# Six layer normalisations of a decoder: the squared channel halves are added on VectorE before one variance product

### Which function is being tuned?

```python
def _layernorm(x, axis=-1, eps=1e-05):
    m = jnp.mean(x, axis=axis, keepdims=True)
    v = jnp.var(x, axis=axis, keepdims=True)
    return (x - m) / jnp.sqrt(v + eps)
```

### What does the change do?

In all six normalisations VectorE adds the second half of the squares to the first, in place (`squares`), between the centring of the next tile and the scaling of an earlier one. TensorE then makes one variance product per tile from the sum, and waits for the addition (`both_done`) in place of ScalarE's squaring.

```diff
--- before.py
+++ after.py
@@ -112,6 +112,7 @@
     ps_var = [st.ps(f"var{k}") for k in range(3)]
     sum_done, mean_done, cen_done, sq_done, var_done = (
         st.sem(n) for n in ("sum_done", "mean_done", "cen_done", "sq_done", "var_done"))
+    both_done = st.sem("both_done")
     ln_done, rs_done, norm_done, stored = (st.sem(n) for n in ("ln_done", "rs_done", "norm_done", "stored"))
     x_here = [st.sem(f"x_here{t}") for t in range(NT)] if x_in is not None else None
     cols = [slice(t * W, (t + 1) * W) for t in range(NT)]
@@ -141,12 +142,10 @@
                 mm.then_inc(mean_done, 1)
 
             def var(t):
-                pe.wait_ge(sq_done, t + 1)
+                pe.wait_ge(both_done, t + 1)
                 if t >= 3:
                     pe.wait_ge(ln_done, t - 2)
-                for c in range(C):
-                    mm = pe.matmul(ps_var[t % 3][:], mean_w[:], sq[:, t % 2, c, :], start=c == 0, stop=c == C - 1)
-                mm.then_inc(var_done, 1)
+                pe.matmul(ps_var[t % 3][:], mean_w[:], sq[:, t % 2, 0, :], start=True, stop=True).then_inc(var_done, 1)
 
             for t in range(NT + 1):
                 if t < NT:
@@ -161,6 +160,10 @@
                 dve.tensor_tensor(xf[:, :, cols[t]], xf[:, :, cols[t]],
                                   ps_mean[t % 3][:].unsqueeze(1).to_broadcast([P, C, W]), ALU.subtract).then_inc(cen_done, 1)
 
+            def squares(t):
+                dve.wait_ge(sq_done, t + 1)
+                dve.tensor_tensor(sq[:, t % 2, 0, :], sq[:, t % 2, 0, :], sq[:, t % 2, 1, :], ALU.add).then_inc(both_done, 1)
+
             def scale(t):
                 dve.wait_ge(rs_done, t + 1)
                 dve.wait_ge(cen_done, t + 1)
@@ -170,6 +173,8 @@
             for t in range(NT + LAG):
                 if t < NT:
                     centre(t)
+                if 1 <= t <= NT:
+                    squares(t - 1)
                 if t >= LAG:
                     scale(t - LAG)
 
```

### What does the profiler show before the change?

The page is one execution under the profiler, slowest core; times in us unless marked ns, Lnnn a source line. Parts: engine busy times, 40 slices in busy tenths (PEclk is TensorE's granted clock), DMA queues, the critical chain, the costliest instruction groups (busy, mean ns, idle before and its releaser), DMA issues. The chain is left out here.

```text
span 4753.0 us, 64240 instructions
## 1 busy us (share of the span) xinstructions
PE 3844.5 (81%) x19294; PEld 2535.6 (53%) x19310; DVE 3196.3 (67%) x7347; ACT 2036.9 (43%) x4483; POOL 501.5 (11%) x695
## 2 busy tenths in 40 slices
PE   6566666666666637778989999899998999999999
PEld 3344444454454434344655555434445777777776
DVE  4999999999999993876767777634445333333333
ACT  5344444444444412775655556565653111111112
POOL 1111111111111111211000001101110000000000
PEclk7566666666666657999999999899999999999999
DMA  0000000000000001000000000000003000000001
GB/s 21 7 8 9 7 10 7 8 7 8 10 7 8 7 7 44 28 22 10 1 2 1 1 1 1 23 0 0 0 0 133 9 9 10 1 10 9 9 5 67
DMA packets 53045, 62.69 MB, mean 13 GB/s; under 512 B 6319, under 2 KB 34657, under 8 KB 52016
## 3 DMA queue, kind: packets, MB, share of 16 engines
q1 hardware_dynamic: 50672, 58.53, 3.7%
q0 software_dynamic: 1024, 0.28, 0.2%
q10 hardware_dynamic: 1088, 0.84, 0.1%
HBM read 42.83 MB, written 16.25 MB: 12 GB/s over the span
## 5 line engine op out<-in xcount | busy, mean ns | idle before, releaser
L2707 DVE TENSOR_TENSOR mesa_far_products<-mesa_far_products 128x128 f32<-128x128 f32 (+22 forms) x656 | 399.6, 609 | 3.3
L2699 DVE TENSOR_TENSOR mesa_far_products<-mesa_U 128x1760 f32<-128x1760 f32 (+3 forms) x224 | 401.5, 1793 | 0.0
L1840 DVE TENSOR_REDUCE nsa_top<-nsa_scores 128x4 f32<-128x256 f32 (+2 forms) x384 | 181.6, 528 | 111.4 <-PE nsa_scores L1521 93.2
L2148 PE MATMUL mesa_bank<-mesa_identity,mesa_k_beta 128*128 128x128 f32 x64 | 21.2, 434 | 281.4 <-ACT mesa_solution L2298 281.4
L2190 PE MATMUL mesa_bank<-mesa_v,mesa_weights 128*128 128x16 f32 x1024 | 186.6, 325 | 73.9 <-DVE mesa_weights L2636 55.6
L2190 PEld LDWEIGHTS mesa_bank<-mesa_v,mesa_weights 128*128 128x128 f32 x1024 | 184.7, 274 | 110.5 <-DVE mesa_weights L2636 84.0
L2139 PE MATMUL mesa_bank<-mesa_kk,all_x 128*128 128x136 f32 x1024 | 206.0, 362 | 42.1 <-issue 34.2
L2350 ACT ACTIVATE all_x<-mesa_bank 128x512 f32<-128x512 f32 x128 | 76.0, 597 | 364.0 <-DVE mesa_weights L2636 338.2
L2123 PE MATMUL mesa_bank<-mesa_log_f_upto,mesa_after 128*128 128x512 f32 x256 | 225.6, 979 | 6.1 <-ACT all_x L2350 5.2
L2139 PEld LDWEIGHTS mesa_bank<-mesa_kk,all_x 128*128 128x128 f32 x1024 | 186.8, 261 | 61.8 <-issue 59.5
L509 ACT ACTIVATE ffn_hidden_b<-ffn_hidden_b,ffn_row_scales 128x256 f32<-128x256 f32 x128 | 65.0, 507 | 327.4 <-DVE ffn_hidden_b L567 327.4
(11 more groups left out here) (493 smaller groups left out, 9669.7 us busy)
## 6 DMA issues: line engine op xcount, KB each, us to landing
x_out<-all_x SPq DMA_DIRECT2D x16, 512.0 KB, 6.5
all_x<-x_out SPq DMA_DIRECT2D x15, 512.0 KB, 7.8
mesa_x_chunk<-in_x SPq DMA_DIRECT2D x32, 128.0 KB, 2.5
mesa_x_residual<-in_x SPq DMA_DIRECT2D x32, 128.0 KB, 2.5
x_out<-mesa_wo_out SPq DMA_DIRECT2D x32, 128.0 KB, 2.2
x_out<-ffn_x_tile SPq DMA_DIRECT2D x7, 512.0 KB, 3.1
ffn_h_w<-in_h1T SPq DMA_DIRECT2D x3, 1024.0 KB, 11.4
ffn_h_w<-in_h2T SPq DMA_DIRECT2D x3, 1024.0 KB, 15.3
```

Source lines behind the costliest of these rows:

```text
L1840: dve.tensor_reduce(mx[:, u, r, :], S_[:, :, cols], AX.X, ALU.max).then_inc(s["max_done"], 1)
L2699: a = step(dve.tensor_tensor(far_p[:, 0:rows * size, :].rearrange("p (i j) s -> p i j s", i=rows), U[:, 0:rows, r:DH + 1, :], U[:, r, 0:ro ...
L2707: a = step(dve.tensor_tensor(far_p[:, 0:half * size, :], far_p[:, 0:half * size, :], far_p[:, (left - half) * size:left * size, :], ALU.add))
```

### How long did it take before?

| what | before |
|---|---|
| time, median of 3 runs | 4756.27 us (4756.09 to 4760.13) |
| profiled execution: its own time, its span | 4754.84 us, 4753.0 us |
| mean granted TensorE clock over the span | 0.848 |
| TensorE, VectorE, ScalarE, GpSimd busy | 81%, 67%, 43%, 11% of the span |
| first to last start of the eight centrings (L161), in each of the six normalisations | 18.3 us |
| 4726 to 4742 us (inside ln1c): TensorE, VectorE, ScalarE, GpSimd busy | 16.00, 12.58, 13.13, 5.42 us of 16 |
| variance products (L148), each normalisation | 32 passes, 15.5 us busy |

### What did the forecast say?

Prediction: TensorE paces the normalisations, and a closed loop with VectorE lengthens tiles to 3.89 us. Adding 7.2 us per normalisation, 43 for six, gives 4756 + 43 = 4799; 2 us for the clock makes 4801 us, range 4786 to 4828.

### Faster or slower?

Run time went up by 1.9%.

The changed kernel takes 4849.91 us (median of 4 runs, 4846.3 to 4852.18) against 4758.2 us for the kernel before on the same chip: ratio 1.0191, 95% interval 1.0177 to 1.0204. It is 92 us slower, about twice what was forecast.

The account below looks back on a forecast made before the run.

Parts of the forecast that it names:

- the loop: In the normalisations, centring, addition, variance and mean wait on each other in turn; five of seven intervals grow by 1.28 us.
- the clock: TensorE's granted clock in the normalisations, called the open point, with TensorE about 44% busy; 2 us were added for it.
- The direction: Whole kernel: slower was given a chance of 0.96, same 0.02 and faster 0.02.
- the ring: TensorE's and VectorE's queues in a normalisation: centring to next centring takes 3.89 us in place of about 2.61.
- The hand-over from the addition to the variance product: From VectorE to TensorE in each looped tile: 0.06 us of the 3.89.
- the prediction's sum: Growth of 7.2 us per normalisation, 43 us for six, before the 2 us for clock trouble.
- a kernel without the loop: Normalisations if only the loop were absent: VectorE's 3.1 us per tile would give about 4775 us; no chance stated.
- a clock that is low throughout: TensorE at 1.2 GHz throughout: about 1.9 us more per looped tile, some 60 us, giving 4860 us; no chance stated.
- The addition's price: VectorE's addition of 128x512 f32 in each tile: 0.69 us, as recorded elsewhere in this kernel.
- a tile that VectorE alone limits: A normalisation tile paced by VectorE's work including the addition: 3.1 us.
- The tail: End of each normalisation: grows by some 0.5 us, as the last addition stands behind a scaling.

### Why was the prediction wrong: the loop was right, the clock was all but left out of the sum?

**The direction and the ring: right.** The prediction said that the centring of tile t+1 would wait for a mean product that stands behind the variance product of tile t-1, which waits for an addition queued behind the centring of tile t, 3.89 us in place of 2.61. The profile after shows this chain, each step released by the one before: the variance product waited 1.96 us for the addition, and each centring waited for the mean product. The hand-over from the addition to the variance product, 0.06 us in the sum without a row that showed it, was 0.06. With TensorE's clock held up by two products that nobody reads, each turn took 3.94 us and the kernel 4808 us, 49 us above the kernel before; the prediction's sum was 43. With the mean product one place ahead in TensorE's queue and nothing else changed, it took 4782 us, where the prediction gave about 4775 for a kernel without the loop.

**The clock: the step that failed.** The prediction saw that TensorE would be busy about 44% of the time, quoted one stretch at a granted clock of 0.66 and another at 1.00 at about the same share, and then put 2 us into the sum for it. It was worth 42 us: 4850 us with the change alone, 4808 us with two products per tile that nobody reads put into TensorE's wait. They end before the addition does and so lengthen nothing; what differs in the loop is the length of TensorE's products, at a granted clock of 0.70 and 1.00 in the last normalisation. In the changed kernel a turn took 4.65 or 5.57 us in alternation. The prediction named 60 us for a clock that is low throughout, which was a fair bound; the measured loss lies between it and the 2 us, and nearer to the bound.

Neither stretch that the prediction quoted resembled the loop. The one at 1.00 was 7 us at the end of a normalisation in which TensorE had just been busy for 16 us of 16. The one at 0.66, 40 us long, holds two long waits of TensorE and not one in every few microseconds (waits in 260 to 300 us of the kernel before: what for, us in total, times, longest):

```profile
PE mesa_bank L2148 <- ACT mesa_solution L2298: 12.0, 1, 12.0
PE mesa_bank L2207 <- POOL mesa_o_normed L2526: 8.9, 1, 8.9
```

That its 0.66 came near the measured 0.67 to 0.70 shows no likeness. With about the same busy share and 0.66 in one stretch, 1.00 in the other, the share alone could not decide; 2 us in the sum had no row behind them.

The Trainium skill, page "TensorE: Matmul & The Clock Gate", section "HAM oscillation — how this bites in real kernels", describes a matmul kernel in which TensorE waits about 3 to 5 us for a DMA in every turn of its loop, and every turn starts again at the lower clock. This trace agrees in part: in the last normalisation the lower clock comes back in every steady turn (a mean product of about 1.75 us instead of 1.02), but behind a wait of 1.96 us, and only every second turn begins at it (variance products of 1.13 and 2.07 us in alternation).

**The addition's price: sized from records, a little too high for the room, right for the ring.** The prediction took 0.69 us from another stage. In the changed kernel the records show 0.68 to 0.76. In the ring the whole record counts, as TensorE waits for its end. On a full VectorE it costs 0.60 us, start to next start: with the same addition beside the old kernel, its sum read by nobody, a tile took 2.87 us, where the prediction gave 3.1 us for a tile that VectorE alone limits, and the kernel 4762.5 us, a ratio of 1.0005 (0.9995 to 1.0015). VectorE's room by itself thus makes 3 us of the 92 by the times, 8 by the rows.

**The tail: 1.2 us, not 0.5.** The prediction let the time behind the last centring grow by some 0.5 us. From the last centring to the end of the last scaling in ln1c it took 8.2 us after (4837.7 to 4845.9) against 7.0 before (4741.6 to 4748.6), and also 8.2 with the clock held up. Six such differences are 7 us.

**The main cause of the outcome.** The addition was put where it closes a ring through two engines' queues, and the ring's idle time brings TensorE's clock down. By differences of medians: the ring and the clock together about 68 us (4850 against 4782 with the mean product ahead), 42 of them the clock (4850 against 4808 with the two products that nobody reads) and 26 the ring at full clock. The split is good to some 7 us, as the kernel with the mean product ahead lies 13 to 27 us above the kernel before by its interval, and its own clock was 0.84 to 0.90. Its rows account for the remaining 23 us: the centrings take 14 us longer over the six normalisations than before, the tails 7 to 8. How much of that is a fuller VectorE, slow first tiles or the lower clock was not taken apart. With one variance product per tile and no addition, in a kernel that leaves out half of the variance, the time was 4745 us.

**What stays open.** Some 10 us of the profiled difference lie outside the normalisations, mostly in the sparse attention between the third and the fourth normalisation, which has the same instructions in both. The windows of that stage, before and then after:

```profile
2156.00:3043.00 887.00, 793.38 (x7332) 504.99 (x7333) 618.95 (x1668) 503.72 (x1133) 84.86 (x178) 0.95 0.01 3
```

```profile
2203.00:3099.00 896.00, 804.50 (x7332) 512.35 (x7333) 619.81 (x1668) 504.40 (x1133) 84.72 (x178) 0.93 0.01 3
```

It took 887 us in the profile before and with the addition beside the old kernel, the two kernels with two variance products per tile, and 893 to 897 in the profiles of the four kernels with one. Its granted clock is 0.93 to 0.95, and 0.94 stands beside 887, 893 and 894 alike. No run told why, and with one profile of each kernel it can be chance. The other way to open the ring, the addition ahead of the centring in VectorE's queue, was not run.

### What carries over to other kernels?

Before moving work to an engine with spare time, write down the queues of both engines in order and look for a ring: if A's next step waits for B's, and B's stands behind a product that waits for something queued behind A's present step, the tile costs the sum of the ring and the spare time is worth nothing. Here a swap of two products in TensorE's queue was worth 68 us.

Price each step of such a ring on TensorE at both clocks. A stretch of the trace is a safe witness for the granted clock only where TensorE's waits are like those of the ring, in length and in number. Here two stretches with the same busy share had 0.66 and 1.00, and neither was like it. Without such a witness, let the forecast and its range lie between the sums at the two clocks.

On an engine whose queue is full, take the cost of an instruction from start to next start; on a chain between engines, take the length of its record.

### What did the runs show of the hardware?

More work made the changed kernel faster: two products of 512 columns per tile that nobody reads raised the granted clock from 0.70 to 1.00 and took 42 us off. The Trainium skill says in "TensorE: Matmul & The Clock Gate", section "What's actually happening", that the lower clock is the default and that activity releases it; the pair of runs agrees, with 0.70 and 4850 us against 1.00 and 4808 us.

The clock did not settle at one level in the ring. It changed inside the turns, so that the variance product alternated between 1.13 and 2.07 us while each mean product took about 1.75 us. The gaps in these turns of 4.65 and 5.57 us were 1.96 us. In the kernel without the addition, with TensorE busy 66% of the last normalisation and gaps of 0.3 to 0.7 us in its steady tiles, the clock was 0.95.

Consecutive VectorE instructions overlap: a subtraction recorded at 1.21 us was followed 1.13 us later by an addition, and that, recorded at 0.69, after 0.60 by the next.
